# 177 identity transposes at 17 places in TensorE's order of a four-block graph network kernel

## The chip, the cores and the metric

The kernel runs on all 8 cores of one Trainium2 chip, four on each of two dies. Every core does the same program on an eighth of the batch, and no core waits for another. The time of a run is the device time in microseconds of the slowest core. A core's span is the time from its first to its last instruction. TensorE's clock has two levels, 2.4 GHz (granted clock 1.00) and 1.2 GHz (0.50); the profile records which is granted.

## The reference

Input `x` is 64 graphs of 128 nodes with 384 features, `adj` a sparse 0/1 matrix for each. Four blocks follow each other, each with a normalised, rectified input and a residual:

```python
h = jnp.maximum(_layernorm(x, axis=-1), 0.0)
x = x + _L0_gnn_ref(h, adj, ...)   # 2 layers: softmax(h h^T) * adj, three projections, layer norm
h = jnp.maximum(_layernorm(x, axis=-1), 0.0)
x = x + _L1_gnn_ref(h, adj, ...)   # 12-head attention, masked by adj
h = jnp.maximum(_layernorm(x, axis=-1), 0.0)
x = x + _L2_gnn_ref(h, adj, ...)   # 2 layers: left and right bilinear scores, exp * adj, layer norm
h = jnp.maximum(_layernorm(x, axis=-1), 0.0)
x = x + _L3_gnn_ref(h, adj, ...)   # 12-head attention, adj added to the scores, output projection
```

## The kernel before

A core holds 8 graphs as four pairs (p = 0 to 3). The two layers of the first block are s = 0 and 1, the first attention is s = 2, the third block is s = 3 and 4, the last attention is s = 5. Every product of f32 values is made of three f16 products (a high and a low part of each side): `parts`, lines 966 to 970, whose three matmuls are L968, L969 and L970 in the profile.

The order of all work is written out by hand, one string of steps for each engine (`SCHEDULE`). A step reads `kind.s.p`, and on TensorE `@` gives its PSUM banks: `q.2.1@01` is the q projection of layer 2, pair 1, into banks 0 and 1. The kinds that matter here:

- `T` (six transposes, L996) turns the normalised activations `work`; ScalarE's `ln` makes them, ScalarE's `Th` and VectorE's `Tl` (hT_lo, L596) read the result. `A` turns an attention matrix `at` (two transposes), `OT` the output of a head group (three).
- `u`, `hl`, `hr`, `hs`, `hh`, `v`, `ml`, `mr`, `q`, `k`, `wo` are projections and products with 9 to 27 matmuls.
- `sc0`, `sc1` are the scores of 12 heads of one graph (36 small matmuls, L1079). VectorE's `ma` (max_h, L745) reads them, ScalarE takes the exponentials (`ex`, scores L924) and splits them (`ph`, er L801; the low part `pl` on GpSimd, er L545), a transposing DMA issued by SyncE turns them (`dt`, eT<-er), and `pv0`, `pv1` multiply them with the values (36 matmuls).
- ScalarE's `qh`, `kh` and VectorE's `qb`, `kb`, `ql`, `kl` (p_hi, p_lo) read `q` and `k`; in layer 2 GpSimd's `qw`, `kw` (p_lo, L521) take the low part.

Engines go through their strings strictly in order. Each step ends with an increment of a semaphore. On TensorE a step first waits until the last readers of its PSUM banks are done, found from the banks in the string:

```python
BEFORE = banks_before()      # (kind, s, p) -> readers of what its banks held
...
for reader in BEFORE[kind, s, p]:
    pe.wait_ge(done[signal_of(reader[0])], nth[reader])
```

and then each kind waits for its data, `T` for `ln`, `u`, `q`, `k` for `Tl`, `sc` for the low parts of q and k, `OT` for VectorE's `pn` (work, L772), `wo` for `Ol`, `pv` for the turned exponentials. So `u.0.0@0` waits for `Tl.0.0` twice: bank 0 held what `T.0.0@01` wrote, whose last reader is `Tl.0.0`, and `Tl.0.0` is its data as well. `T.5.3@01` waits for `ma1.5.1`, which reads the scores that stood in banks 0 and 1, and for `ln.5.3`.

Of the kernel before, what the change touches and what calls it, by code (L numbers as in the profile page):

```python
# [16 lines left out]
P = 128  # L17
# [19 lines left out]
SCALE = {2: UNIT * HD ** -0.5, 5: UNIT * D ** -0.5}  # L37
U_SCALE = UNIT * D ** -0.5
LN_EPS, L0_EPS, L2_EPS, SUM_EPS = 1e-5, 1e-12, 1e-3, 1e-10
MASKED = -9000000000000000.0  # L40
LOWEST = -3.0e38
LN_SA = 9.704060527839234
# [149 lines left out]
def signal_of(kind):  # L192
    base = kind.rstrip("0123456789")
    return base if base in BY_GRAPH else kind
# [62 lines left out]
def build(nc, x, adj, adj_T, weights, biases, rows, beta, out):  # L257
    with ExitStack() as ctx:
        def sb(name, shape, dt=F32):
            return ctx.enter_context(nc.sbuf_tensor(name, shape, dt))  # L260
# [11 lines left out]
        ident = sb("ident", [P, P])  # L272
# [41 lines left out]
        psum = ctx.enter_context(nc.psum_tensor("psum", [P, BANKS, BANK], F32))  # L314
# [13 lines left out]
        def of(kind, s, p):  # L328

            banks = BANKS_OF[kind, s, p]  # L330
            return psum[:, banks[0]:banks[0] + len(banks), :].rearrange("p b n -> p (b n)")
# [224 lines left out]
        def _(v):  # L556
# [13 lines left out]
            for kind, s, p, _ in steps_in("vector"):  # L570
# [142 lines left out]
                elif kind == "sb1":  # L713
                    v.wait_ge(adj_loaded[p], 16)
                    last = nc.vector.tensor_scalar(s_bias[:, p, :, :], adj_s[:, p, :, :], 0.0, MASKED / SCALE[2],
                                                   ALU.is_le, ALU.mult)
# [246 lines left out]
        def _(pe):  # L963
# [31 lines left out]
            def transpose(dst, src):  # L995
                return nc.tensor.transpose(dst, src, ident[:, :])  # L996

            pe.wait_ge(ident_ready, 1)
            for kind, s, p, banks in steps_in("tensor"):
# [3 lines left out]
                for reader in BEFORE[kind, s, p]:  # L1003
                    pe.wait_ge(done[signal_of(reader[0])], nth[reader])
                dst = of(kind, s, p) if base != "sc" else None
                if kind == "T":
                    if s in NORMED:
                        pe.wait_ge(done["ln"], nth["ln", s, p])
# [122 lines left out]
```

## Time and profile before

| | |
|---|---|
| median of 3 runs | 370.29 us (368.19 to 370.33) |
| the profiled execution | 370.07 us |
| its slowest core, 7 | span 368.3 us, mean granted clock 0.971 |
| spans of cores 0 to 7 | 366.7, 364.7, 365.4, 363.5, 365.7, 365.4, 364.7, 368.3 us |
| outside the span | 370.07 - 368.3 = 1.8 us |

The profile has, for each engine, when an instruction started and how long it took, what ended the idle time before it, and the granted clock over any stretch. A matmul's time includes the drain of the array, so six transposes that follow each other closely take less than six times one. The granted clock is on record only from the first change on: before about 14 to 20 us it is printed as 1.00, while the durations show the lower level.

### The profile page before, as it was taken

The page shows a single profiled execution, that of the slowest core. Times are in us where ns is not written, and L with a number is a line of the kernel's source. Part 1 is how long each engine was busy: PE and PEld are TensorE (multiplying, and loading weights), DVE is VectorE, ACT ScalarE, POOL GpSimd, SP SyncE. Part 2 cuts the span into 40 slices and gives each one's busy share as a digit, 9 for nine tenths or more (in the row PEclk, how much of TensorE's full clock was granted, in tenths as well). Part 3 has the DMA queues.
Part 4 walks back from the last instruction along what each step waited for, and adds up shares of the span by engine and source line. Part 5 has one row for each costly group of instructions (what it writes and reads, how often), then busy time and mean ns, then how long its engine had stood idle before and what let it go on. Part 6 is the DMA issues. An engine that isn't in the chain of part 4 may idle for free.

```text
span 368.3 us, 9137 instructions; the slowest of 8 cores (363.5 to 368.3 us)
## 1 busy us (share of the span) xinstructions
PE 333.6 (91%) x3440; PEld 247.9 (67%) x3440; DVE 276.0 (75%) x911; ACT 266.7 (72%) x585; POOL 243.5 (66%) x285
## 2 busy tenths in 40 slices
PE   0799999999989889886999999999999699899696
PEld 0666666666648567675778878887787468576474
DVE  4647779796676786885695765486678889999964
ACT  3577666777543699999888575766957599999950
POOL 5314946727998979997989453152657688998740
PEclk9999999999999999997999999999999879999699
DMA  7932235221001004474879202502100002959894
GB/s 202 263 128 66 67 106 196 64 82 70 2 0 66 2 2 87 87 117 79 114 148 201 30 1 66 159 14 67 49 17 2 1 2 41 126 107 129 153 155 159
DMA packets 57500, 31.53 MB, mean 86 GB/s; under 512 B 51696, under 2 KB 54000, under 8 KB 57456
## 3 DMA queue, kind: packets, MB, share of 16 engines
q1 hardware_dynamic: 55440, 23.68, 31.7%
q10 hardware_dynamic: 2016, 7.28, 6.7%
q8 instruction: 27, 0.44, 0.5%
q14 instruction: 17, 0.14, 0.2%
HBM read 16.79 MB, written 1.57 MB: 50 GB/s over the span
## 4 chain that ended last, share of the span: by engine, by line
PE 48%; ACT 19%; POOL 14%; DVE 8%; DMA 5%; issue 4%; SPq 1%; POOLq 0%; DVEq 0%; ACTq 0%
PE psum L968 15%; PE psum L970 15%; PE psum L969 15%; ACT scores L924 8%; ACT er L801 3%; PE psum L996 3%; DMA eT<-er 3%; ACT work L812 2%; DMA stage_w<-weights 2%; POOL work L487 2%; POOL work L481 2%; ACT p_hi L801 2%; POOL er L545 2%; POOL p_lo L521 2%; POOL p_lo L539 1%
## 5 line engine op out<-in xcount | busy, mean ns | idle before, releaser
L968 PE MATMUL psum<-w_hi,hT_hi 128*128 128x384 f16 x264 | 88.2, 334 | 1.2 <-DVE max_h L745 1.1
L969 PE MATMUL psum<-w_lo,hT_hi 128*128 128x384 f16 x264 | 88.1, 334 | 0.0
L970 PE MATMUL psum<-w_hi,hT_lo 128*128 128x384 f16 x264 | 88.0, 333 | 0.0
L968 PE MATMUL psum<-hT_hi,w_hi 128*128 128x256 f16 x288 | 79.6, 277 | 2.5 <-DVE hT_lo L596 1.5
L969 PE MATMUL psum<-hT_lo,w_hi 128*128 128x256 f16 x288 | 79.5, 276 | 0.0
L970 PE MATMUL psum<-hT_hi,w_lo 128*128 128x256 f16 x288 | 79.5, 276 | 0.0
L545 POOL TENSOR_TENSOR er<-scores,er 128x512 f16<-128x512 f32 x48 | 56.1, 1186 | 7.2 <-ACT er L801 7.2
L924 ACT ACTIVATE scores<-scores,max_h 128x128 f32<-128x128 f32 x192 | 59.4, 391 | 0.2
L539 POOL TENSOR_TENSOR p_lo<-work,p_hi 128x768 f16<-128x768 f32 x24 | 40.5, 1691 | 26.0 <-ACT p_hi L801 26.0
L616 DVE SCALAR_TENSOR_TENSOR work<-psum,row 128x768 f32<-128x768 f32 x36 | 34.2, 951 | 11.7 <-PE psum L970 9.7
L801 ACT ACTIVATE p_hi<-work 128x768 f16<-128x768 f32 x32 | 26.9, 841 | 21.0 <-DVE work L616 14.1
L996 PE MATMUL psum<-ident,work 128*128 128x128 f32 x168 | 25.8, 295 | 17.8 <-ACT work L812 13.9
L970 PEld LDWEIGHTS psum<-w_hi,hT_lo 128*128 128x128 f16 x264 | 26.3, 100 | 18.2 <-issue 1.7
L968 PEld LDWEIGHTS psum<-w_hi,hT_hi 128*128 128x128 f16 x264 | 26.4, 100 | 17.8 <-issue 1.5
L969 PEld LDWEIGHTS psum<-w_lo,hT_hi 128*128 128x128 f16 x264 | 26.4, 100 | 16.2 <-issue 1.3
L567 DVE SCALAR_TENSOR_TENSOR p_lo<-psum,p_hi 128x768 f16<-128x768 f32 x24 | 22.5, 950 | 16.8 <-ACT p_hi L801 16.7
L996 PEld LDWEIGHTS psum<-ident,work 128*128 128x128 f32 x168 | 20.5, 151 | 21.2 <-issue 12.6
L968 PEld LDWEIGHTS psum<-hT_hi,w_hi 128*128 128x128 f16 x288 | 28.5, 99 | 7.6 <-DVE hT_lo L596 1.8
L812 ACT ACTIVATE work<-x_cur,shift,rstd 128x384 f32<-128x384 f32 x32 | 20.8, 698 | 14.8 <-POOL shift L475 14.8
L969 PEld LDWEIGHTS psum<-hT_lo,w_hi 128*128 128x128 f16 x288 | 28.6, 99 | 3.7
L970 PEld LDWEIGHTS psum<-hT_hi,w_lo 128*128 128x128 f16 x288 | 28.5, 99 | 3.6
L801 ACT ACTIVATE hT_hi<-psum 128x768 f16<-128x768 f32 (+1 forms) x32 | 22.8, 724 | 10.4 <-PE psum L996 10.1
(123 smaller groups left out, 873.9 us busy)
## 6 DMA issues: line engine op xcount, KB each, us to landing
stage_w<-weights ACTq DMA_DIRECT2D x10, 576.0 KB, 4.4
stage_w<-weights SPq DMA_DIRECT2D x9, 576.0 KB, 5.0
x_cur<-x SPq DMA_DIRECT2D x4, 384.0 KB, 5.5
out<-work SPq DMA_DIRECT2D x8, 192.0 KB, 1.9
row<-rows SPq DMA_DIRECT2D x1, 960.0 KB, 8.4
eT<-er SPq DMA_TRANSPOSE x48, 3.4
row<-rows SPq DMA_DIRECT2D x1, 576.0 KB, 11.7
row<-rows ACTq DMA_DIRECT2D x1, 576.0 KB, 5.5
```

Source lines behind the costliest of these rows:

```text
L481: last = nc.gpsimd.tensor_tensor(work[:, p, :, :], work[:, p, :, :], wide("gain", s), ALU.mult)
L539: last = nc.gpsimd.tensor_tensor(half(p_lo, p, k), work[:, p, :, :], half(p_hi, p, k), ALU.subtract)
L545: last = nc.gpsimd.tensor_tensor(er[:, j, c, 1, :, :], scores[:, j, R * c:R * c + R, :], er[:, j, c, 0, :, :], ALU.subtract)
L567: return nc.vector.scalar_tensor_tensor(out=dst, in0=src, scalar=scale, in1=hi, op0=ALU.mult, op1=ALU.subtract)
L616: last = nc.vector.scalar_tensor_tensor(out=work[:, p, :, :], in0=by_graph(job, s, p), scalar=PROJ, in1=wide(BIASED[kind], s), op0=ALU.mul ...
L801: return nc.scalar.activation(dst, src, func, scale=scale)
L812: last = nc.scalar.activation(work[:, p, g, :], src[:, p, g, :], ACT.Relu if kind == "ln" else ACT.Identity, bias=shift[:, p, g:g + 1], sc ...
L924: last = nc.scalar.activation(scores[:, j, h, :], scores[:, j, h, :], ACT.Exp, bias=max_h[:, p, j, 1, h:h + 1])
L968: nc.tensor.matmul(dst, lhs[0], rhs[0], start=first, stop=False)
L969: nc.tensor.matmul(dst, lhs[0], rhs[1], start=False, stop=False)
L970: return nc.tensor.matmul(dst, lhs[1], rhs[0], start=False, stop=last)
L996: return nc.tensor.transpose(dst, src, ident[:, :])
```

## The change

A table `WARM` names 17 steps of TensorE and a count for each, 177 in all. Behind the wait for the banks and ahead of the wait for the data, TensorE then turns the identity matrix that many times into the first of the step's banks, with the step's own writes after it. Nothing reads the result.

```diff
+WARM = {("T", 0, 0): 40, ("T", 0, 1): 4, ("u", 0, 0): 13, ("T", 2, 0): 13, ("sc1", 2, 0): 10, ("q", 2, 1): 11,
+        ("pv1", 2, 0): 4, ("sc0", 2, 2): 8, ("T", 3, 0): 5, ("pv1", 2, 1): 8, ("A", 4, 3): 12, ("T", 5, 1): 10,
+        ("T", 5, 3): 9, ("k", 5, 3): 5, ("sc1", 5, 3): 11, ("OT1", 5, 0): 7, ("wo0", 5, 1): 7}
...
                 for reader in BEFORE[kind, s, p]:
                     pe.wait_ge(done[signal_of(reader[0])], nth[reader])
                 dst = of(kind, s, p) if base != "sc" else None
+                for _ in range(WARM.get((kind, s, p), 0)):
+                    transpose(psum[:, banks[0], 0:P], ident[:, :])
```

Lines after the table move down by 3, and after the loop by 5: `parts` is L971 to L973, the transpose L999, the scores L1084.

TensorE's first rows (`T.0.0`, `T.0.1`, `u.0.0`) before:

```order
L996 MATMUL psum<-ident,work 128x128 [waits ln_done,ident_ready]
L996 MATMUL psum<-ident,work 128x128 x11
L968 MATMUL psum<-hT_hi 128x128 [waits Tl_done]
L969 MATMUL psum<-hT_lo,hT_hi 128x128
L970 MATMUL psum<-hT_hi,hT_lo 128x128
```

and now, where `ident` alone is the new work:

```order
L999 MATMUL psum<-ident 128x128 [waits ident_ready]
L999 MATMUL psum<-ident 128x128 x39
L999 MATMUL psum<-ident,work 128x128 [waits ln_done]
L999 MATMUL psum<-ident,work 128x128 x5
L999 MATMUL psum<-ident 128x128 x4
L999 MATMUL psum<-ident,work 128x128 x6
L999 MATMUL psum<-ident 128x128 [waits Tl_done]
L999 MATMUL psum<-ident 128x128 x12
L971 MATMUL psum<-hT_hi 128x128
```

The first 40 wait only for the identity; the 13 of `u.0.0` carry the wait for `Tl` themselves, and the matmuls behind them wait for nothing more.

TensorE at `q.2.1`, behind the last rows of `sc0.2.0`, before:

```order
L1079 MATMUL psum<-p_lo,p_hi 128x128 x4
L1079 MATMUL psum<-p_hi,p_lo 128x128 x4
L968 MATMUL psum<-hT_hi,w_hi 128x256 [waits Tl_done]
L969 MATMUL psum<-hT_lo,w_hi 128x256
L970 MATMUL psum<-hT_hi,w_lo 128x256
```

and now:

```order
L1084 MATMUL psum<-p_lo,p_hi 128x128 x4
L1084 MATMUL psum<-p_hi,p_lo 128x128 x4
L999 MATMUL psum<-ident 128x128 [waits Tl_done]
L999 MATMUL psum<-ident 128x128 x10
L971 MATMUL psum<-hT_hi,w_hi 128x256
L972 MATMUL psum<-hT_lo,w_hi 128x256
L973 MATMUL psum<-hT_hi,w_lo 128x256
```

The wait for `Tl` moved from the first matmul of `q.2.1` to the first of the 11 transposes ahead of it.

TensorE at `OT1.5.0`, near the end, behind the last rows of `sc1.5.3` and `OT0.5.0`, before:

```order
L1079 MATMUL psum<-p_hi,p_lo 128x128 x4
L996 MATMUL psum<-ident,work 128x128 x3
L996 MATMUL psum<-ident,work 128x128 [waits pn_done]
L996 MATMUL psum<-ident,work 128x128 x2
L968 MATMUL psum<-val_hi,eT 128x33 [waits turned01,turned00,turned02,vw_done,Ol_done]
```

and now:

```order
L1084 MATMUL psum<-p_hi,p_lo 128x128 x4
L999 MATMUL psum<-ident,work 128x128 x3
L999 MATMUL psum<-ident 128x128 [waits pn_done]
L999 MATMUL psum<-ident 128x128 x6
L999 MATMUL psum<-ident,work 128x128 x3
L971 MATMUL psum<-val_hi,eT 128x33 [waits turned01,turned00,turned02,vw_done,Ol_done]
```

The wait for `pn` moved to the added transposes, and the turned output follows them. The first of the 11 at `sc1.5.3` has `ma_done` in the same way, the first of the 5 at `k.5.3` has `ql_done`, and those at `pv1.2.0`, `T.3.0`, `T.5.1`, `T.5.3` and `wo0.5.1` have `ma_done`.

## Rows read from the trace of the kernel before

**Rows 1.** The page of core 7, the slowest: span, busy time, clock in 40 slices

```profile
span 368.3 us, 9137 instructions; the slowest of 8 cores (363.5 to 368.3 us)
...
PE 333.6 (91%) x3440; PEld 247.9 (67%) x3440; DVE 276.0 (75%) x911; ACT 266.7 (72%) x585; POOL 243.5 (66%) x285
...
PEclk9999999999999999997999999999999879999699
```

**Rows 2.** Spans and mean granted clock of the cores

```profile
core 0: 366.7 us, clock 0.971
```

**Rows 3.** Waits of PE, core 7: who, for whom, us, times, longest us

```profile
PE psum L996 <- ACT work L812: 13.9, 5, 10.3
PE psum L1079 <- POOL p_lo L521: 2.5, 2, 1.4
PE psum L968 <- DVE hT_lo L596: 2.3, 2, 1.5
...
PE psum L996 <- DVE max_h L745: 2.1, 2, 1.2
PE psum L968 <- DVE max_h L745: 1.8, 2, 1.1
PE psum L996 <- DVE work L772: 1.6, 2, 1.4
...
PE psum L1079 <- DVE max_h L745: 1.5, 1, 1.5
PE psum L968 <- DVE p_lo L567: 0.8, 1, 0.8
```

**Rows 4.** Timeline, core 7, first work: start us, us, engine, line, tiles [idle <-releaser]

```profile
1.76 0.29 POOL L427 TENSOR_SCALAR_AFFINE_SELECT ident<-ident 128x128 f32<-128x128 f32 x1 [0.24 <-POOL m_ul L425]
...
10.34 2.79 PE L996 MATMUL psum<-ident,work 128*128 128x128 f32 x12 [10.34 <-ACT work L812]
13.97 0.29 PE L968 MATMUL psum<-hT_hi 128*128 128x128 f16 x1 [0.83 <-DVE hT_lo L596]
```

**Rows 5.** Timeline of PE on core 0, the first twelve transposes

```profile
10.95 2.79 PE L996 MATMUL psum<-ident,work 128*128 128x128 f32 x12 [10.95 <-ACT work L812]
```

**Rows 6.** Windows on core 0: us, PE (x) PEld DVE ACT POOL, PEclk, DMA, GB/s

```profile
14.36:18.36 4.00, 4.00 (x37) 2.84 (x37) 3.41 (x8) 1.70 (x4) 2.11 (x6) 1.00 0.92 294
```

**Rows 7.** Windows on core 7, same columns

```profile
13.97:20.65 6.68, 6.68 (x36) 4.29 (x37) 3.40 (x8) 2.56 (x5) 2.84 (x7) 1.00 0.76 248
172.16:177.38 5.22, 5.22 (x33) 3.67 (x29) 2.37 (x7) 3.75 (x10) 3.97 (x4) 0.57 0.00 0
312.00:354.00 42.00, 35.95 (x577) 26.83 (x576) 39.45 (x190) 41.97 (x115) 37.18 (x32) 0.92 0.83 131
```

**Rows 8.** Windows on core 3, same columns

```profile
169.38:172.43 3.05, 3.05 (x27) 2.55 (x28) 1.10 (x3) 3.02 (x9) 3.05 (x2) 1.00 0.02 5
```

**Rows 9.** Timeline of PE, core 7 and then core 0, first transposes of layer 2

```profile
110.54 0.84 PE L996 MATMUL psum<-ident,work 128*128 128x128 f32 x6 [1.63 <-ACT work L812]
...
108.38 0.85 PE L996 MATMUL psum<-ident,work 128*128 128x128 f32 x6 [1.63 <-ACT work L812]
```

**Rows 10.** Timeline of ACT, core 7, behind q and k of pair 1

```profile
141.71 0.84 ACT L801 ACTIVATE p_hi<-work 128x768 f16<-128x768 f32 x1 [0.59 <-DVE work L638]
```

**Rows 11.** Chain of waits, core 7: start us, us, what

```profile
165.79 5.21 DMA eT<-er
...
354.95 4.57 DMA eT<-er
```

**Rows 12.** Timeline of PE on core 7, layer 5

```profile
290.76 0.41 PE L996 MATMUL psum<-ident,at 128*128 128x128 f32 x2 [1.57 <-ACT at L902]
...
319.87 0.87 PE L996 MATMUL psum<-ident,work 128*128 128x128 f32 x6 [1.21 <-DVE max_h L745]
```

**Rows 13.** Timeline of PE on core 3, layer 5

```profile
285.85 0.41 PE L996 MATMUL psum<-ident,at 128*128 128x128 f32 x2 [1.57 <-ACT at L902]
...
314.42 0.88 PE L996 MATMUL psum<-ident,work 128*128 128x128 f32 x6 [1.21 <-DVE max_h L745]
```

## The prediction

> **What bounds the kernel now.** I read the page first: TensorE is busy for 91% of core 7's span, and the row of the granted clock dips in three places, in the 19th slice, in the 32nd and 33rd, and in the 38th [rows 1]. The low clock does not show in the first microseconds, where nothing is on record yet, but durations tell: the first twelve transposes take 2.79 us on core 7 and on core 0 [rows 4, 5], about 0.21 us each, while six take 0.87 us and two take 0.41 us later on, so four more cost 0.46 us, about 0.11 us each [rows 12]. I take 0.109 us at 2.4 GHz and 0.213 us at 1.2 GHz for one added transpose.
>
> Then I compared cores, since they do the same work and differ in when their clock rose and fell. The stretch from the first matmul of u.0.0 to the first of hl.0.1 (36 matmuls) is 6.68 us on core 7 and 4.00 us on core 0 [rows 6, 7]. The 27 matmuls of mr.3.0, from 172.16 us on core 7, take 5.22 us at a mean clock of 0.57; on core 3, which kept its clock, the same stretch is 3.05 us [rows 7, 8]. From A.4.3 to T.5.3 it is 319.87 - 290.76 = 29.11 us on core 7 and 314.42 - 285.85 = 28.57 us on core 3 [rows 12, 13]: TensorE's loss at the second dip is nearly hidden by VectorE (T.5.3 waits for max_h on both). In the first half TensorE sets the pace: hl.0.1 starts 20.65 - 18.36 = 2.29 us later on core 7 than on core 0, and T.2.0 still 110.54 - 108.38 = 2.16 us later [rows 6, 7, 9]. In the last attention ScalarE does: it is busy for 41.97 of the 42 us from 312 to 354 [rows 7].
>
> So the low clock costs core 7 at most 2.7 + 2.2 + 0.5 = 5.4 us ahead of the tail. The third dip costs nothing that I can find, as the last pv waits for a transposing DMA issued at 354.95 us which took 4.57 us [rows 11], and that hangs on ScalarE's exponentials, not on TensorE.
>
> **The change part by part.** What an added group costs is a question of which of two waits ends last. The group stands behind the wait for the banks. If the data come later than the banks, it fills an idle stretch; if the last reader of the bank is what TensorE waits for, it starts when the step could have started, and delays it by its full length.
>
> *Groups that fill a wait.* T.0.0's 40 can start when the identity is made, at 1.76 + 0.29 = 2.05 us, and take 4.4 us at full and 8.5 us at low clock; ln.0.0 comes for 10.34 us [rows 4]. The worst end is 10.6 us, so nothing to 0.3 us. T.2.0's 13 (1.42 us) fit in 1.63 us [rows 9], sc1.2.0's 10 (1.09 us) in the wait for p_lo, of which there are two with 2.5 us together [rows 3], A.4.3's 12 (1.31 us) in 1.57 us [rows 12]. pv1.2.1's 8 (0.87 us) lie under a DMA from 165.79 us that takes 5.21 us, to 171.00 us [rows 11]. All these I price at nothing. T.0.1's 4 (0.4 to 0.9 us) delay T.0.1, but u.0.0 waits for hT_lo of pair 0 for 0.83 us anyway [rows 4]; nothing.
>
> *u.0.0's 13.* Bank and data are the same wait, hT_lo [rows 3, 4]. They cost 1.42 us at full clock, 2.77 us at low. Against this stands the clock: if the first 40 raise it and it stays, u.0.0 and hl.0.0 take 4.00 us. Core 7: 1.42 - 2.68 = -1.3 us. Core 0, whose clock was already up at u.0.0, only pays: +1.4 us.
>
> *The middle.* q.2.1's 11 also stand behind hT_lo: 1.20 us. Behind q.2.1 come ScalarE's and GpSimd's parts of q, and ScalarE, whose only slack there is the 0.59 us ahead of kh.2.1 [rows 10], is then on the chain to the DMA of pv1.2.1 [rows 11]. Bounds 0.6 and 1.2 us; I take 1.0 us. pv1.2.0's 4, sc0.2.2's 8 and T.3.0's 5 cost TensorE 0.44, up to 0.87 and 0.55 us, but it waits there for others, again in pv1.2.1; nothing, unless the DMA lands early. With these groups in its idle stretches TensorE should keep the full clock, so mr.3.0 gives back 5.22 - 3.05 = 2.2 us on core 7, 2.1 us on core 0.
>
> *Layer 5.* T.5.1's 10 (1.09 us) start late, behind ma0.5.0, and may end 0.6 us after ln.5.1; hidden by VectorE as above. With the full clock A.4.3 to T.5.3 gives 0.5 us. T.5.3's 9 stand behind max_h: +0.98 us for TensorE, dense work up to q.5.3, whose low part ql.5.3 releases k.5.3's 5 (p_lo, 0.8 us [rows 3]): +0.55 us. ScalarE reads k.5.3 and has no idle time to absorb this [rows 7]. TensorE is late by 1.5 us, of which 0.2 us was slack; I take 1.3 us, bounds 0.5 and 1.5. The 11, 7 and 7 of sc1.5.3, OT1.5.0 and wo0.5.1 (1.20, 0.76, 0.76 us) all stand behind their release [rows 3]. ScalarE has its exponentials to do meanwhile and reads these results late; nothing, and up to 2.7 us if that cover is gone. The lower bound is a gain of 1 us, as OT1.5.0 and wo0.5.1 run at full clock.
>
> *Sum, in the profiled execution's time (span plus 1.8 us; 370.07 us, 0.2 us under the median of 370.29).* Core 7: 368.3 - 1.3 + 1.0 - 2.2 - 0.5 + 1.3 = 366.6 us. Core 0: 366.7 + 1.4 + 1.0 - 2.1 - 0.5 + 1.3 = 367.8 us [rows 2]. The slowest core would be 0: 369.6 us.
>
> *Does the clock stay up at the start?* TensorE will idle between the last of the 40 and T.0.0, work for 16 x 0.109 = 1.7 us, and idle again until hT_lo is there at 13.9 us. Such a pair of idle stretches around little work is what preceded the last dip: 1.5 us ahead of sc1.5.3 and 1.4 us ahead of OT1.5.0 [rows 1, 3]. On some of eight cores I expect the clock to fall back there. That core pays 13 x 0.104 = 1.35 us more, and about 0.7 us more for u.0.0 and hl.0.0 at low clock: +2.0 us, and would end at 369 us if it is one of the middle cores, 369.8 us if it is core 0. With eight cores to draw from I take 369.0 us: **370.8 us**.
>
> The Trainium skill ("TensorE: Matmul & The Clock Gate", Part 4: PE-mode transpose) says that the full clock does not engage for transposes, since they do not count as work in the same way. By that rule no group would raise or hold the clock. The trace speaks against it. On core 0 nothing but twelve transposes ran before 14.36 us, and the 36 matmuls from there took 4.00 us, the pace of full clock; on core 7, which had the same twelve, they took 6.68 us [rows 4 to 7]. The transposes can have counted, while when the clock rises differs from core to core.
>
> **The rivals.** (A) *The groups only fill idle time.* Then the gains stand alone: core 7 at 368.3 - 5.4 = 362.9 us, core 0 at 366.7 - 2.6 = 364.1 us, the others (363.5 to 365.7 us [rows 1] before, with smaller losses to the clock) up to 364.5 us: 366.3 us, 1.1% faster. For it speaks that every place has an idle stretch; against it that at nine places the first added transpose carries the very wait that ended last.
>
> (B) *Slower: the groups behind a release lie on the path, above all in the tail.* The place is T.5.3 to wo0.5.1: 39 transposes, 39 x 0.109 = 4.25 us instead of 1.3. It decides if the last pv follows TensorE and VectorE instead of ScalarE. Core 0: 367.8 + 2.95 = 370.8 us, 372.6 us in all; if the middle's 1.9 us and T.5.1's 0.6 us come too, 375.1 us, 1.3% slower. VectorE reads each of these results, and is nearly full (39.45 of 42 us [rows 7]); against it, ScalarE is fuller.
>
> (C) *The transposes do not hold the clock.* Then u.0.0's 13 cost 2.77 us, nothing comes back in mr.3.0, and the tail is paid partly at 0.213 us (OT1.5.0, wo0.5.1), say 1.7 us: core 7 at 368.3 + 2.8 + 1.0 + 1.7 = 373.8 us, 375.6 us in all, 1.4% slower. Core 0's rows speak against it.
>
> (D) *The clock is held at the start but falls in the middle all the same.* mr.3.0 keeps its 2.1 us: core 0 at 369.9 us, 371.7 us.
>
> **How the numbers follow.** A measurement here can tell about 1% from no change: 366.6 and 374.0 us around the median. The forecast has 0.55, (D) 0.13, (A) 0.09, (B) 0.16, (C) 0.07. All of the forecast and (D) lies within 1%, and a third of (B), its cheaper form; a little of (A)'s weight is for results at 367 us. So faster 0.08, within 1% 0.75, slower 0.17. The range reaches from the forecast without a fallback and with the middle and tail at their lower bounds, 369.6 - 2.8 = 366.8 us, to 374.6 us, between the two forms of (B).
>
> **What would show it right or wrong.** The 40 should start at about 2 us, and full clock come before 10 us. T.2.0, sc1.2.0 and A.4.3 should start as before against their neighbours, and u.0.0, q.2.1, T.5.3, k.5.3, sc1.5.3, OT1.5.0 and wo0.5.1 each start later than their release by the length of their group. mr.3.0 should take 3.05 us on every core. From sc1.5.3 on TensorE should be late by over 2 us and the last pv by only 1.3 us; if the last pv is later by 3 us or more, (B) is right. If all cores lose the clock as before, (C) is. A core that falls back before u.0.0 should be the slowest. The prediction is wrong if the slowest core gains over 3.7 us, above all if q.2.1's delay does not reach pv1.2.1.

## The result

| | before | after |
|---|---|---|
| median | 369.54 us (367.89 to 370.73, 21 runs) | 370.90 us (20 runs from 368.74 to 372.94, one of 415.06) |
| ratio | | 1.0035, 95% interval 1.002 to 1.0051 |
| profiled execution | 370.07 us, slowest core 7 | 371.43 us, slowest core 0 |
| its spans, cores 0 to 7 | 363.5 to 368.3 us, mean 365.5 | 364.6 to 369.7 us, mean 367.8 |

In some executions of any of these kernels the cores of one die show a lower granted clock and take longer, as in the one of 415.06 us: ratios, and medians from here on, are of the other executions alone.

The forecast was 370.8 us, within 1% of before, and so it came. As a change it was less close: 0.5 us over the 370.29 us of three runs was forecast, and 1.4 us over the 369.54 us of 21 runs came. Cores and page of the changed kernel, for [rows 1, 2]:

```profile
core 0: 369.7 us, clock 0.995
...
core 3: 364.6 us, clock 1.000
core 4: 368.8 us, clock 0.991
```

```profile
PE 346.8 (94%) x3617; PEld 264.4 (72%) x3617; DVE 275.2 (74%) x911; ACT 266.8 (72%) x585; POOL 242.9 (66%) x285
...
PEclk9999999999999999999999999999999999999999
```

The dips of [rows 1] are gone from the clock's row (a slice of 9.2 us prints 9 down to 0.90, so a short dip can hide in it), TensorE is busier by 13 us (its slowest core then and now), and the kernel is a little slower. What PE of core 0 waits for, in the form of [rows 3]:

```profile
PE psum L999 <- DVE max_h L748: 5.7, 6, 1.5
PE psum L971 <- DMA eT<-er: 3.3, 3, 2.9
PE psum L999 <- ACT work L815: 3.3, 4, 1.9
PE psum L999 <- DVE hT_lo L599: 3.3, 3, 1.4
```

The waits for max_h and hT_lo have not gone (5.7 and 3.3 us here, 5.4 and 2.3 us on core 7 before); L999 now has them because the transposes stand behind the wait and not in it. TensorE's timeline on core 0, for [rows 4, 5]:

```profile
2.11 6.82 PE L999 MATMUL psum<-ident 128*128 128x128 f32 x40 [2.11 <-POOL ident L430]
10.78 0.88 PE L999 MATMUL psum<-ident,work 128*128 128x128 f32 x6 [1.85 <-ACT work L815]
...
14.14 1.64 PE L999 MATMUL psum<-ident 128*128 128x128 f32 x13 [1.39 <-DVE hT_lo L599]
15.62 0.22 PE L971 MATMUL psum<-hT_hi 128*128 128x128 f16 x1
```

The 13 begin when hT_lo is there, and u.0.0 follows 1.48 us later. The 40 themselves, in three windows (us, PE busy and its count, clock, DMA, GB/s):

```profile
2.11:4.24 2.13, 2.13 (x10) 1.00 0.91 299
4.24:6.37 2.13, 2.13 (x12) 1.00 1.10 222
6.37:8.50 2.13, 2.13 (x20) 1.00 0.94 233
```

In the first window one starts every 0.213 us, in the last every 0.109 us (its count of 20 includes one that was still running): the clock rose while TensorE had done nothing but transpose the identity. On the eight cores it rose between 5.2 and 7.7 us. The Trainium skill ("TensorE: Matmul & The Clock Gate", Part 4: PE-mode transpose) has it that transposes do not count as the work that brings the full clock; here they did, on every core, so the measurement decides against the rule.

Where the time went, from the starts of the steps, as a mean over the eight cores of the two profiled executions:

| stretch | before | after |
|---|---|---|
| start to T.0.0 | 10.82 | 10.54 |
| T.0.0 to hl.0.1 | 8.87 | 9.12 |
| hl.0.1 to T.2.0 | 89.94 | 89.86 |
| T.2.0 to T.3.0 (with q.2.1) | 57.97 | 58.98 |
| T.3.0 to pv1.2.1 (with the wait for the DMA) | 2.30 | 2.91 |
| pv1.2.1 to sc1.2.3 (with mr.3.0) | 5.02 | 4.59 |
| sc1.2.3 to A.4.3 | 113.35 | 113.51 |
| A.4.3 to the end | 77.28 | 78.28 |

The groups that I called free ahead of T.3.0 and at A.4.3 cost nothing that these stretches show; two places pay, q.2.1 and the last block; and the clock gives less than it should. The windows from mr.3.0 to sc1.2.3, for [rows 7, 8], first core 7 and then core 0:

```profile
172.08:175.12 3.04, 3.04 (x34) 2.55 (x31) 1.10 (x3) 3.01 (x10) 2.21 (x2) 1.00 0.00 0
...
173.77:178.48 4.71, 4.71 (x34) 3.40 (x31) 2.37 (x7) 2.23 (x6) 3.28 (x3) 0.64 0.01 3
```

Core 7 has the 3.05 us that I wanted for all. Core 0 does not, and the chain of waits shows why: its pv1.2.1 waited 2.9 us for a transposing DMA, which took 6.82 us where the one in [rows 11] took 5.21, and the clock fell just behind that wait (1.00 up to mr.3.0, 0.64 in it). The last pv, as before, waits for such a DMA too.

```profile
165.91 6.82 DMA eT<-er
...
357.05 3.85 DMA eT<-er
```

Cores 1 and 6 did the same (4.63 and 4.23 us). From T.3.0 to pv1.2.1 these three took 3.7 to 4.6 us, 2.0 to 2.9 of them in that wait; the five that kept the clock took 1.5 to 2.6 us and waited 0 to 1.0. The three are among the four slowest.

### The profile page after: what moved, and what is told of

Its sections match the earlier page's. It is cut to its first block, busy times and chain, and to the rows that moved or that the text cites. A ratio compares the mean times of both kernels' runs of the same rounds, so it can differ in the third digit from the quotient of the medians.

```text
span 369.7 us, 9486 instructions; the slowest of 8 cores (364.6 to 369.7 us)
## 1 busy us (share of the span) xinstructions
PE 346.8 (94%) x3617; PEld 264.4 (72%) x3617; DVE 275.2 (74%) x911; ACT 266.8 (72%) x585; POOL 242.9 (66%) x285
## 4 chain that ended last, share of the span: by engine, by line
PE 46%; POOL 19%; ACT 12%; DVE 10%; DMA 6%; issue 5%; SPq 1%; POOLq 0%; DVEq 0%
PE psum L971 14%; PE psum L973 14%; PE psum L972 13%; PE psum L999 5%; ACT scores L927 5%; DMA eT<-er 4%; POOL er L548 4%; POOL work L490 2%; ACT work L815 2%; POOL work L484 2%; ACT er L804 2%; DVE scores L748 2%; POOL rstd L454 2%; DMA x_cur<-x 1%; POOL p_lo L542 1%
## 5 line engine op out<-in xcount | busy, mean ns | idle before, releaser
L971 PE MATMUL psum<-w_hi,hT_hi 128*128 128x384 f16 x264 | 86.1, 326 | 0.0
L973 PE MATMUL psum<-w_hi,hT_lo 128*128 128x384 f16 x264 | 86.1, 326 | 0.0
L972 PE MATMUL psum<-w_lo,hT_hi 128*128 128x384 f16 x264 | 86.1, 326 | 0.0
L971 PE MATMUL psum<-hT_hi,w_hi 128*128 128x256 f16 x288 | 79.3, 275 | 0.4 <-DVE work L641 0.4
L973 PE MATMUL psum<-hT_hi,w_lo 128*128 128x256 f16 x288 | 79.3, 276 | 0.0
L548 POOL TENSOR_TENSOR er<-scores,er 128x512 f16<-128x512 f32 x48 | 57.3, 1210 | 7.3 <-ACT er L804 7.0
L973 PEld LDWEIGHTS psum<-w_hi,hT_lo 128*128 128x128 f16 x264 | 25.8, 98 | 17.1
L971 PEld LDWEIGHTS psum<-w_hi,hT_hi 128*128 128x128 f16 x264 | 25.8, 98 | 15.6 <-DVE work L641 0.3
L999 PE MATMUL psum<-ident 128*128 128x128 f32 x177 | 25.0, 294 | 11.9 <-DVE max_h L748 5.7
L971 PEld LDWEIGHTS psum<-hT_hi,w_hi 128*128 128x128 f16 x288 | 28.5, 99 | 4.8 <-DVE work L641 0.6
L999 PEld LDWEIGHTS psum<-ident 128*128 128x128 f32 x177 | 21.5, 151 | 14.3 <-DVE max_h L748 7.1
L973 PEld LDWEIGHTS psum<-hT_hi,w_lo 128*128 128x128 f16 x288 | 28.4, 99 | 3.5
```

The lines of the kernel that those rows point to most:

```text
L548: last = nc.gpsimd.tensor_tensor(er[:, j, c, 1, :, :], scores[:, j, R * c:R * c + R, :], er[:, j, c, 0, :, :], ALU.subtract)
L971: nc.tensor.matmul(dst, lhs[0], rhs[0], start=first, stop=False)
L972: nc.tensor.matmul(dst, lhs[0], rhs[1], start=False, stop=False)
L973: return nc.tensor.matmul(dst, lhs[1], rhs[0], start=False, stop=last)
```

## The experiments

All ratios are against runs of the kernel before on the same chip. The first four kernels ran on one chip (before 371.5 us), the other eight on another, in two groups of four: the changed kernel once more, the two with its loads moved and the one with u.0.0's 13 ahead of the bank wait (before 369.5 us), and the rest (before 370.05 us). Since the time is that of the slowest of eight cores, I also use the mean of the eight spans over a kernel's timed runs ("mean core"), which is less subject to chance, as its distance to before. Its 95% interval is 0.2 to 0.6 us either way, so a difference of 0.7 us between two kernels is clear of noise and one of 0.2 us is not.

**Without the 13 at u.0.0, without the 11 at q.2.1, without the 39 of the last block, and the five fillers alone.** Each edit is in the table only; the first three take out, in turn,

```diff
-("u", 0, 0): 13
...
-("q", 2, 1): 11
...
-("T", 5, 3): 9, ("k", 5, 3): 5, ("sc1", 5, 3): 11, ("OT1", 5, 0): 7, ("wo0", 5, 1): 7
```

and the fourth keeps

```diff
+WARM = {("T", 0, 0): 40, ("T", 2, 0): 13, ("sc1", 2, 0): 10, ("pv1", 2, 1): 8, ("A", 4, 3): 12}
```

> The changed kernel without the 13 transposes ahead of u.0.0. My theory (a group behind a release delays its step by its length): u.0.0 starts right behind hT_lo, its delay behind it 0.1 us instead of 1.4, and T.2.0 comes at 107.5 to 108.5 us on the cores that keep their clock (108.9 to 109.8 us with the 13). The price is that TensorE stays idle longer there, so the clock falls back on more cores than the one of eight, and such a core gets to T.2.0 at 110 us or later. Ratio to before 0.998 to 1.003. Rival (the 13 hold the clock for the rest of the start and are worth their length): most cores fall back, T.2.0 at 110 us and more on at least five of them, ratio 1.005 or more.

> The changed kernel without the 11 transposes ahead of q.2.1. My theory: q.2.1 starts 6.8 us after sc1.2.0 (8.03 us with the 11), and the 1.2 us are kept up to T.3.0: T.2.0 to T.3.0 57.6 to 57.8 us instead of 58.97 us on every core. Ratio to before 0.999 to 1.001. Rival (ScalarE and GpSimd have slack there and the 11 cost the end nothing): T.2.0 to T.3.0 stays at 58.9 us or falls by less than 0.4 us, ratio 1.0035.

> The changed kernel without the 39 transposes at T.5.3, k.5.3, sc1.5.3, OT1.5.0 and wo0.5.1. My theory (ScalarE sets the tail, 1.3 us of their 4.25 reach the end): from A.4.3 to the end 76.7 to 77.3 us in the mean of the cores, against 78.3 us with them and 77.3 us in the kernel before; the low clock from about 342 us is back and costs nothing. Ratio to before 1.000. Rival (TensorE and VectorE set the tail, all 4.25 us reach the end): about 74 to 75 us, ratio 0.992.

> Only the five groups that fill a wait for data are left: 40 at T.0.0, 13 at T.2.0, 10 at sc1.2.0, 8 at pv1.2.1, 12 at A.4.3; the 94 others are out. My theory: these five cost nothing; T.0.0, sc1.2.0 and A.4.3 stand as before against their neighbours; part of the gain stays (T.2.0 at 107.5 to 108.5 us on cores whose clock stays up at the start, mr.3.0 in 3.05 us on perhaps half of the cores). Ratio to before 0.993 to 0.998, the fastest of these four. Rival (the clock is worth little, and what the groups cost has been the whole difference): ratio 1.000, and cores with full clock in mr.3.0 no earlier at A.4.3. Second rival (the fillers cost something themselves): ratio above 1.000.

| kernel | ratio, 95% interval | mean core |
|---|---|---|
| without u.0.0's | 1.009 (1.0056 to 1.0125) | +2.3 us |
| without q.2.1's | 1.0096 (1.0058 to 1.0133) | +2.2 us |
| without the last block's | 1.0008 (0.9983 to 1.0034) | +0.5 us |
| fillers alone | 0.9963 (0.9942 to 0.9984) | -0.6 us |

The last two went as expected. From A.4.3 to the end the kernel without the 39 takes 77.0 us (76.7 to 77.5 on the eight cores) where the changed kernel takes 78.3. The first two gave their delay back at the place of the edit (u.0.0 at 13.9 to 14.8 us, sc1.2.0 to q.2.1 in 6.77 us instead of 8.02), and came out slower all the same, against what I expected of both. Without u.0.0's 13, hl.0.1 to T.2.0 took 90.1 to 94.6 us instead of 89.8, so T.2.0 came at 110 us or later on five cores, as the rival has it, though not by its mechanism: the clock had fallen back before hl.0.1 on core 6 alone (5.7 us for u.0.0 and hl.0.0 instead of 3.9), and cores 0 and 3 waited there for hT_lo of pair 1 for 0.9 us. Core 5 took 21.0 us from A.3.0 to T.4.0. Without q.2.1's 11, 0.75 of the 1.25 us were left at T.3.0, and core 2 took 23.4 us from A.3.0 to T.4.0, the other seven 16.5 to 17.7. That stretch on core 2 (us, PE, PEld, DVE, ACT, POOL, clock, DMA, GB/s), its wait, and its chain:

```profile
201.62:225.00 23.38, 18.95 (x174) 15.08 (x169) 11.53 (x29) 9.94 (x16) 9.75 (x14) 0.85 0.42 42
204.50:210.07 5.57, 1.14 (x9) 0.49 (x6) 1.16 (x4) 2.59 (x3) 0.00 (x0) 0.89 1.25 84
210.07:216.18 6.11, 6.11 (x63) 4.73 (x63) 3.92 (x16) 0.37 (x1) 2.17 (x3) 0.54 0.00 0
```

```profile
PE psum L971 <- DMA eT<-er: 4.4, 1, 4.4
```

```profile
200.08 9.94 DMA eT<-er
```

A transpose that usually lands 3.3 us after its issue took 9.94 us, TensorE waited for 4.4 us, and the 6 us behind the wait ran at a mean clock of 0.54. What ran beside it, from 196 to 203 us:

```profile
stage_w<-weights ACTq DMA_DIRECT2D x1, 576.0 KB, 8.4
eT<-er SPq DMA_TRANSPOSE x4, 7.6
```

ScalarE's load of weights 13 was on its way with the last transposes of the pair. The Trainium skill ("DMA: Bandwidth & Descriptors", Queues, rings and completion order) says that the queues of SyncE and ScalarE are rings on the same 16 engines, which take turns between them. That would make a theory: removing a group moves SyncE's transposes against the large loads. The rival was that this chip's transfers were slow for every kernel, as before was slower there too.

**The changed kernel once more, and with two loads moved.** The rows of layer 3 (192 KB, not the 576 KB of the expectation below) and weight load 13 (576 KB) are issued from stretches of ScalarE's string where no transposes are under way:

```diff
-        "qh.2.2 ln.2.3 ph10.2.0 sn0.2.1 ex02.2.1 ph02.2.1 ex01.2.1 ph01.2.1 ex00.2.1 kh.2.2 vh.2.2 sn1.2.1 Th.2.3 "
+        "qh.2.2 ln.2.3 ph10.2.0 sn0.2.1 ex02.2.1 ph02.2.1 ex01.2.1 ldr.3.0 ph01.2.1 ex00.2.1 kh.2.2 vh.2.2 sn1.2.1 Th.2.3 "
...
-        "ldr.3.0 sn1.2.2 ph00.2.2 Th.3.0 kh.2.3 ex12.2.2 ex10.2.2 ph10.2.2 ph12.2.2 ex11.2.2 ph11.2.2 mrh.3.0 "
+        "sn1.2.2 ph00.2.2 Th.3.0 kh.2.3 ex12.2.2 ldw.13.0 ex10.2.2 ph10.2.2 ph12.2.2 ex11.2.2 ph11.2.2 mrh.3.0 "
...
-        "ph00.2.3 ln.3.2 mrh.3.1 sm4.3.0 ldw.13.0 Ah.3.0 Th.3.2 wh.13.0 cr.3.0 hhh.3.1 ue.3.1 mlh.3.2 ln.3.3 mrh.3.2 "
+        "ph00.2.3 ln.3.2 mrh.3.1 sm4.3.0 Ah.3.0 Th.3.2 wh.13.0 cr.3.0 hhh.3.1 ue.3.1 mlh.3.2 ln.3.3 mrh.3.2 "
```

> The changed kernel once more, unedited, as the measure for the others of this call. The two kernels without the group at u.0.0 and without the group at q.2.1 came out at 1.009 and 1.0096 of the kernel before where the changed kernel had 1.0035, though each had its 1.3 us back at the place of its edit. Theory 1 (phase): taking a group away moves SP's transposes of the attention weights against the large loads, and the changed kernel keeps 1.0035 on any chip: 1.002 to 1.005. Rival 2 (chip): that chip's transfers are slower than the first one's, which hurts whatever kernel reaches them early: then the changed kernel too comes out at 1.007 to 1.012, and the two groups cost nothing to keep or leave.

> The changed kernel with two load issues moved in ScalarE's order: the rows of layer 3 (576 KB) from 166 us to 153 us, and weight load 13 (576 KB) from 197 us to 172 us, both into stretches without transposes on the DMA queues. Theory 1 (the transposes of the attention weights are late where a large load runs beside them, and TensorE waits for them at pv1.2.1 and pv0.2.3): the transposes issued at 164 to 166 us land in 3.3 to 4.5 us instead of 5 to 6.8, the wait before pv1.2.1 shrinks on every core by 1 to 2.5 us, A.3.0 to T.4.0 takes 16.4 us on all eight cores, and the time is 1.5 to 3 us under the changed kernel's: ratio 0.996 to 1.000. Rival (the transposes are late by their own traffic or by other cores'): no landing changes, ratio as the changed kernel's.

> The kernel without the 11 transposes at q.2.1 (it took 1.0096 of before), with the same two loads moved. Theory 1: the slow cores of that kernel (A.3.0 to T.4.0 in 23.37 us on core 2 instead of 16.41, 4.4 us of it a wait for a transpose and the rest the clock that fell behind it) come from weight load 13; they go, and the kernel is 1 to 1.3 us under the changed kernel with the loads moved: ratio 0.992 to 0.997. Rival 2 (chip or chance): A.3.0 to T.4.0 stays above 18 us on some core, ratio above 1.005.

> The kernel without the 11 transposes at q.2.1 once more, unedited. It took 1.0096 of before on one chip; with the two loads moved, on another chip, 0.998. Theory 1 (it is that kernel's phase against weight load 13): it repeats at 1.006 or above, with A.3.0 to T.4.0 above 18 us on a core of every slow execution. Rival 2 (it was that chip, where before was slower as well, at 371.5 us): on another chip it comes out at 0.999 to 1.004, at or a little under the changed kernel's 1.0035 to 1.0042; on the same chip (before at 371.5 again) this run can't tell.

| kernel | ratio, 95% interval | mean core | T.3.0 to pv1.2.1 | A.3.0 to T.4.0, longest |
|---|---|---|---|---|
| changed kernel | 1.0042 (1.0014 to 1.007) | +1.65 us | 2.72 us | 16.6 us |
| with loads moved | 1.0009 (0.9987 to 1.0031) | +0.95 us | 1.63 us | 16.4 us |
| without q.2.1's | 1.0063 (1.0037 to 1.009) | +1.8 us | 3.17 us | 17.0 us |
| without q.2.1's, loads moved | 0.998 (0.9954 to 1.0007) | +0.25 us | 1.62 us | 16.4 us |

The changed kernel repeats its 1.0035, as theory 1 has it. Moving the loads takes the wait before pv1.2.1 away in both kernels but for one core each (0.6 and 0.4 us), all eight cores keep the clock in mr.3.0, and A.3.0 to T.4.0 is 16.41 us on all eight cores of both, as theory 1 has it. The changed kernel gains 1.7 us at the median by it, 1.2 by the ratios and 0.7 in the mean core, so the lower end of what I expected or less, and the kernel without q.2.1's 11 stays just above the 0.992 to 0.997 that I gave it. Two things eat into it: the 8 transposes at pv1.2.1 no longer lie under a wait, and the rows, issued at 151 us, now meet an earlier transpose (pv1.2.0 was 0.8 us later on three cores). The 11 at q.2.1 have a price only there: with the loads moved, leaving them out gives 0.7 us of the mean core; without, nothing (+1.8 against +1.65 us), because a TensorE that is there 0.75 us earlier waits 0.45 us longer before pv1.2.1 and loses the rest in parts too small to tell. PE's wait for the transpose on core 2 of the repeated kernel without them, and when that was issued and how long it took:

```profile
PE psum L971 <- DMA eT<-er: 4.5, 1, 4.5
```

```profile
165.48 8.37 DMA eT<-er
```

At 1.0063 the repeat lies above the 0.999 to 1.004 of the rival, though its interval reaches into that, and the stretch of 23 us did not come again. So the direction is the kernel's; the size on the first chip may be the chip's. The changed kernel itself did not run there.

**The 13 of u.0.0 ahead of its bank wait.** They go into a bank of hl.0.0 that nothing is using at that point:

```diff
+EARLY = {("u", 0, 0): (13, ("hl", 0, 0))}
...
+                early, owner = EARLY.get((kind, s, p), (0, None))
+                for reader in BEFORE[owner] if owner else ():
+                    pe.wait_ge(done[signal_of(reader[0])], nth[reader])
+                for _ in range(early):
+                    transpose(psum[:, BANKS_OF[owner][0], 0:P], ident[:, :])
                 for reader in BEFORE[kind, s, p]:
```

> The changed kernel with the 13 transposes of u.0.0 ahead of its wait for the bank, into a bank of the step before last that is free, so that they fill the wait for hT_lo instead of standing behind it. Theory of the prediction (a group behind a release delays its step by its length): u.0.0 starts 1.4 us earlier than in the changed kernel, at 13.9 to 14.8 us, at the full clock on all cores, and hl.0.1 at 18.0 to 18.8. If the input loads of the first 25 us do not bind: T.2.0 comes 89.8 us after hl.0.1, time 1.2 us under the changed kernel's. Rival (input loads bind behind hl.0.1, as in the kernel without the 13, where hl.0.1 to T.2.0 took 90.1 to 94.6 us): T.2.0 lands at 108.9 to 109.9 whatever the start, hl.0.1 to T.2.0 takes 90.3 us or more, and the time is within 0.3 us of the changed kernel's.

Ratio 1.0036 (1.0011 to 1.006), mean core +0.8 us against the changed kernel's +1.65. Timeline of TensorE, core 0:

```profile
12.70 1.58 PE L1000 MATMUL psum<-ident 128*128 128x128 f32 x13
14.45 0.23 PE L972 MATMUL psum<-hT_hi 128*128 128x128 f16 x1 [0.17 <-DVE hT_lo L600]
```

The group fills the wait, all eight cores keep the full clock, and hl.0.1 starts at 17.8 to 18.9 us. T.2.0 then comes 89.8 to 91.2 us later: the theory has the start right (hl.0.1 is 1.9 us earlier than in the repeat of the changed kernel, in the mean), the rival the next stretch (0.6 us given back). The time is 0.6 us under the repeat's, between the two.

**The two groups at T.5.3 and k.5.3 alone.**

```diff
+WARM = {("T", 5, 3): 9, ("k", 5, 3): 5}
```

> The kernel before with the 9 transposes at T.5.3 and the 5 at k.5.3 alone. Prediction's theory: they delay ScalarE's evictions in the last block and carry all of the 1.3 us that the last block lost (A.4.3 to the end 77.0 us without the five groups of the last block, 78.3 with them), while the groups of sc1.5.3, OT1.5.0 and wo0.5.1 cost nothing: A.4.3 to the end 78.2 to 78.7 us with these two, ratio 1.002 to 1.005. Rival (the loss comes with the 25 transposes behind them, in front of sc1.5.3, OT1.5.0 and wo0.5.1, as sc1.5.3 came 1.3 us later than by the two groups): 77.3 to 77.6 us, ratio 0.999 to 1.001.

Ratio 1.004 (1.0021 to 1.0059), mean core +1.4 us. From A.4.3 to the end, windows on core 0: these two alone, then none of the last block's, then the changed kernel:

```profile
287.61:366.50 78.89, 67.98 (x946) 49.87 (x946) 66.79 (x286) 62.95 (x161) 54.45 (x55) 0.91 0.62 102
```

```profile
289.76:366.72 76.96, 65.10 (x942) 48.17 (x942) 66.74 (x286) 62.35 (x161) 54.41 (x55) 0.95 0.57 104
```

```profile
291.88:369.69 77.81, 67.72 (x981) 51.65 (x981) 66.68 (x286) 62.81 (x161) 54.51 (x55) 1.00 0.59 103
```

The means over the cores are 78.9, 77.0 and 78.3 us, and 77.3 before (77.4 and 77.3 in the two kernels of the next experiment, on the same chip as the first of these). The whole loss, and more, is in these two; with the 25 behind them the stretch is 0.6 us shorter, at a clock of 1.00 instead of 0.91 (that the clock is the reason was not tried apart).

**The best parts together, and the loads without any transposes.**

```diff
+WARM = {("T", 0, 0): 40, ("T", 2, 0): 13, ("sc1", 2, 0): 10, ("pv1", 2, 1): 4, ("A", 4, 3): 12}
+EARLY = {("u", 0, 0): (13, ("hl", 0, 0)), ("T", 3, 0): (6, ("pv1", 2, 1))}
-        "... ex00.2.1 kh.2.2 ..."     "ldr.3.0 sn1.2.2 ..."   "... sm4.3.0 ldw.13.0 Ah.3.0 ..."
+        "... ex00.2.1 ldr.3.0 kh.2.2 ..."     "... ex12.2.2 ldw.13.0 ex10.2.2 ..."
```

> What the runs so far point to: the 40 at T.0.0, 13 at T.2.0, 10 at sc1.2.0, 12 at A.4.3, which fill waits for data; 13 ahead of u.0.0's bank wait and 6 ahead of T.3.0's, in banks that are free; only 4 at pv1.2.1; none at q.2.1 and none in the last block; and the rows of layer 3 loaded from 154 us, weight load 13 from 171 us. By the parts: against the changed kernel the 13 give back 0.9 us (mean core), q.2.1 0.7, the last block 1.3, the loads 0.7: mean span 363.5 us where before has 365.4 and the changed kernel 367.1, time 366 us, ratio 0.988 to 0.995. Rival (what is gained ahead of 165 us is lost again in waits for DMA or for ScalarE): ratio 0.996 to 1.000.

> The kernel before, without any identity transpose, with the two loads moved as in the kernel of the best parts. If the late transposes of the attention weights cost it too: 2 us waits before pv1.2.1 shrink to about 0.5, ratio 0.993 to 0.998, and the distance to the kernel of the best parts is what the identity transposes bring. Rival (its waits there were covered, or its half clock takes the place of the wait): 0.998 to 1.002.

The first has 368.63 us, ratio 0.9968 (0.9943 to 0.9992), mean core -1.0 us: faster than before by 1.4 us at the median and than the changed kernel on that chip by 2.6, though only half of what the parts summed to, inside the rival's range and not the theory's, and no better than the fillers alone (0.9963 on the other chip; the two were not run on one). The second has 1.000 (0.9969 to 1.0031), mean core +0.1 us, so the rival holds for it: the loads alone bring nothing, and T.3.0 to pv1.2.1 takes 2.5 us in the mean (2.3 before). The last transposes ahead of pv1.2.1 were still late on four of its cores, 5.3 to 6.0 us where the other four have 3.9 to 4.0. This is core 6's:

```profile
164.79 6.01 DMA eT<-er
```

Weight load 13 was issued behind it at its new place, at 168.17 us, and its first packet moved at 169.26 us, 4.5 us after this transpose was issued, when the ones of the other four cores had landed; so it can't be that load alone that made it late. What the four late ones have, and the others have not, is a 16 KB transfer of the queue q8, which the profile calls `instruction`, in their time, beside the 8 KB of q14 that all have. Queues in the first 3 us of this transpose, and of its like on core 5:

```profile
q14 instruction: 1, 0.01, 4.5%
q8 instruction: 1, 0.02, 2.0%
...
q14 instruction: 1, 0.01, 0.6%
```

Of all transposes of the attention weights in the fourteen profiled executions that had no load of ScalarE's queue beside them, 740 of the 2753 with a transfer of q8 or q14 in their first 3 us took over 4.5 us, and 17 of the 2077 without one. No run tried that cause apart.

The best parts lose in two places. One is pv1.2.1: although the loads are moved, seven of the eight cores wait 1.0 to 1.7 us for the transposing DMA there, where one did in the kernel without q.2.1's 11 and with the loads moved. Core 0, from 160 to 182 us:

```profile
PE psum L970 <- DMA eT<-er: 1.0, 1, 1.0
```

The other is the start. ScalarE's timeline on core 2 and, for comparison, on core 3, and TensorE's on core 2:

```profile
21.76 1.17 ACT L803 ACTIVATE w_hi<-stage_w 128x1152 f16<-128x1152 f32 x1 [1.16 <-DMA stage_w<-weights]
...
19.81 1.16 ACT L803 ACTIVATE w_hi<-stage_w 128x1152 f16<-128x1152 f32 x1
```

```profile
24.18 1.03 PE L998 MATMUL psum<-ident,work 128*128 128x128 f32 x4 [1.55 <-ACT work L814]
```

On core 2 ScalarE waits 1.16 us for weights 2, has `ln.0.2` behind that in its string, and TensorE waits 1.55 us for it. The clock falls there, and hl.0.1 to T.2.0 takes 94.0 us (91.0 in the mean of the cores). The kernel without u.0.0's 13 had the same two waits on its core 2 (94.6 us; mean 91.7), so that is where its gain at u.0.0 went.

## Why the prediction was right, and where it was not

**The fillers: right, but for a part of the 8 at pv1.2.1.** T.0.0 at 10.05 to 11.26 us, hl.0.1 to T.2.0 in 89.8 us, T.2.0 to sc1.2.0 15.93 us (15.90 before), T.5.0 to A.4.3 11.19 us (11.28). Alone they bring 0.6 us of the mean core. The 8 at pv1.2.1 are free only where the transpose is late: on the two cores where it was not, they stand in the 1.5 us from T.3.0 to pv1.2.1.

**"u.0.0's 13 cost 1.42 us at full clock": right in place and size**, 1.48 us on core 0, and they gave the clock back on core 7 (hl.0.1 at 19.23 instead of 20.65 us). Core 7 was to gain 1.3 us and gained 1.4, 0.15 of it because hT_lo came earlier. As a price of the end it was too high: taken out of the way, they return 0.9 us of the mean core, since ScalarE and weights 2 bind next.

**"I take 1.0 us" for q.2.1's 11: right for T.3.0, wrong for the end.** sc1.2.0 to q.2.1 grew by 1.25 us and T.2.0 to T.3.0 by 1.0 us in the mean (1.3 us on the five cores that had taken 57.7 us before, core 0 among them). The step that failed is "is then on the chain to the DMA of pv1.2.1": the row of that DMA showed a landing at 171.0 us, and I took it to move with its issue. Two runs without the group gained nothing; the landing depends on what else is on the queues, and only with the loads moved is the delay worth 0.7 us.

**"mr.3.0 should take 3.05 us on every core": the step that failed.** Five cores did, three took 4.2 to 4.7 us. I had the groups keep the clock through TensorE's idle stretches and overlooked that the longest one, behind the 8 at pv1.2.1, is as long as the transpose is late: 2.0 to 2.9 us on the three, 1.0 us at most on the five. That is case (D), and it struck the slowest core: core 0 gained 0.4 us there instead of 2.1.

**The last block: 0.8 us forecast, 1.0 us measured, by terms that were off both ways.** A.4.3 to T.5.3 is right (core 7: 29.1 - 0.5 + 1.0 = 29.6 us forecast, 29.7 measured). T.5.3's and k.5.3's groups, 1.3 us forecast with a bound of 1.5, cost 1.6 us alone (78.9 against 77.3 us): the term was mis-sized, beyond its bound. The other 25, forecast at nothing, went with up to 0.6 us less, which no run tried apart. And the third dip, of which I wrote that it costs nothing, seems to cost once the work ahead of it is late.

**The fallback: right in kind, wrong in effect.** Core 4's clock fell at 14.5 us, as u.0.0's 13 began, and hl.0.1 started at 21.48 us, 2.1 us after the mean of the others. It wasn't the slowest. Core 0 was: forecast 367.8 us, measured 369.7. Of the 1.9 us between, 1.7 are mr.3.0, 0.9 the later landing and 0.3 the middle, while its start and its last block were 0.4 and 0.5 us cheaper than forecast. So 370.8 met 370.9 us because the 1.2 us that I had added for a fallback at the start stood in for a loss in the middle. The mechanism of the sum (fill or delay) holds at the places of the groups; its agreement to 0.1 us is chance. The lower end of the range was summed wrong too: the terms at their lower bounds (0.4, 0.8 and 1.0 us) give 2.2 us under the forecast without a fallback, not 2.8, so it should have been 367.4 us.

**The rivals.** (A) fell, as the last block's groups cost 1.3 us. (B) fell, as they did not cost 4.25. (C) fell with the clock's rise on the 40. (D) is true of three cores in eight.

Still open is whether the instruction transfers make the transposes late that have no load beside them, as these counts suggest, what becomes of the 0.5 us of q.2.1's delay that were gone before T.3.0, and how much of the first chip's 1.009 and 1.0096 was the chip's.

## What to carry to other kernels

Filler work has to stand ahead of every wait that its step can end on, in a bank that is free then: the same 13 transposes behind the wait cost 1.5 us at their place, ahead of it nothing. Before buying time with it, look at what ends last once TensorE is early: here a weight load at 22 us and a transposing DMA at 171 us took back a half or all. Moving other loads relieved the second in the changed kernel, and did nothing for the kernel before. Where the time is that of the slowest of eight, the mean over the cores tells parts of 0.7 us apart that the slowest core hides.

## What the runs showed of the hardware

- Transposes of the identity alone raised TensorE's clock on every core, between 5.2 and 7.7 us, after a first one at 2.11 us; one started every 0.213 us before and every 0.109 us after.
- A transposing DMA landed after 3.0 us at best, 3.3 to 4.0 us in the median, and 9.9 us at worst, beside a 576 KB load from another engine's queue. This summary of the SyncE line on core 2 of the first kernel without q.2.1's 11 has it:

```profile
DMA to landing us min/median/max: 3.0/4.0/9.9
```

- With a wait of 4.4 us for that transpose, and the low clock behind it, a stretch took 23.4 us that takes 16.4 without.
- Without a load of ScalarE's queue beside them, transposing DMAs that met a transfer of an `instruction` queue in their first 3 us took over 4.5 us in 740 of 2753 cases, the others in 17 of 2077 (all cores of the fourteen profiled executions). That the one makes the other late was not tried apart.
